# Extra matmuls of constants on TensorE in the places where it waits, in the delta layer and at the start of the local layers

## The chip, the cores and the metric

The kernel runs on all 8 cores of one Trainium2 chip: two dies of four cores. Each core computes its own 640 rows of the output, and no core talks to another. The time is that of the slowest core in microseconds (us). The kernel before takes 934.34 us (median of 3 runs, 933.29 to 936.07).

## The reference, cut to what matters

Everything is float32. A gated delta layer comes first, then six local transformer layers.

```python
x = x + delta(layernorm(x))      # 4 sequences of 1024 tokens, D = 128
x = x + local(layernorm(x))
# delta: 6 heads, DK = 128, DV = 32; q, k, v through a causal convolution over 4 tokens and silu,
# q and k normalised, then one state per head, token after token:
S = S * exp(g_t); u = (v_t - k_t S) * beta_t; S = S + k_t u; o_t = q_t S
o = o * rsqrt(mean(o * o) + 1e-5) * norm_w * silu(x @ Wg); out = o @ Wo
# local, 6 times: 16 heads of 64, windows of 32 tokens with the window before, rotary with scales;
# then a gated feed-forward part with layernorm
x = attn(shift(x)) + x
x = ffn(shift(x)) + x
```

## The kernel before

The token recurrence is computed in chunks of 128 tokens: within a chunk a triangular system is solved, between chunks the state is carried on. The delta layer runs as four blocks of code, `t = -1, 0, 1, 2` (line 374 and after), with a barrier of all engines behind each. Block t = -1 normalises the first 512 tokens. Blocks t = 0 and t = 1 (`attend`) each handle 512 tokens, four chunks `b` for 6 heads `h`. Block t = 1 also carries the state of t = 0 on and gives its output (`behind`), and block t = 2 does that alone for the tokens of t = 1. Then come the local layers, a software pipeline over 60 half tiles, whose loop index `g` begins at -8, and a final sum.

In a block that attends, TensorE does in this order: gates and 14 projections `proj(n)` into banks 0 to 3 (line 563), each waiting for ScalarE's `tap_ready` of four projections ago; from n = 10 on behind each the *key sums* of one head (`key_sums`, line 544: four products with a single column of ones that sum the squares of the keys); the last two heads' key sums behind the loop; the cumulated gates (line 701); the decays (line 592), four matmuls per head; the transposed values (lines 713 and 714); key products (line 601). From these VectorE forms the matrices, and solves the 32x32 blocks by substitution (`substitute`, lines 1290 and 1293) in two groups of three heads, g = 0 and g = 1, of 15 steps j each. Meanwhile TensorE sums the squares of the queries (`query_sums`, line 586), forms the query products (line 610) and transposes the keys (`turn_k`, line 619). The solved blocks go through DRAM and come back as `tc`; then the *join* (`JOIN_ORDER`: PART, JOINED and WHOLE_W steps, lines 634 to 689) puts blocks of 32 together to 64 and 128, with TensorE, VectorE and ScalarE in turn. The block ends with `u0` (line 762).

The carried state is one chain per chunk (`with_state` L466, VectorE's `take_w` L1157, `turn_u` L492, ScalarE's `take_u` L793, `next_state` L499, VectorE's `take_state` L1167). In block t = 1 it lies between the projections, in block t = 2 it is all there is, followed by output and norm (lines 444, 450, 456, 436).

Of the kernel before, what the change touches and what calls it, by code (L numbers as in the profile page):

```python
# [18 lines left out]
NB = 4  # L19
# [44 lines left out]

NORM_AFTER = ((JOINED, TO_64, 0), (PART, TO_128, 0), (JOINED, TO_128, 0))
# [38 lines left out]

TURNS = ((A_TURN, -3), (K_TURN, 0), (Q_TURN, 0), (P_TURN, -1))
# [77 lines left out]
def delta_layer(nc, sbuf, names, p, y, msk, ident, ones, cst, c, cols, room_a, prefetch,  # L183
# [7 lines left out]
    with ExitStack() as ctx:  # L191
# [116 lines left out]
        def at_block(n):  # L308
# [26 lines left out]
        lb_ready, eye_ready, solved, th_zeroed, th_spread, joined, p1_zeroed = names(  # L335
            "lb_ready", "eye_ready", "solved", "th_zeroed", "th_spread", "joined", "p1_zeroed")
# [9 lines left out]
        for t in range(-1, ST + 1):  # L346
# [33 lines left out]
            with nc.Block(no_gpsimd_drain=True) as block:  # L380
# [40 lines left out]
                def _(pe):  # L421
                    def turn_x():
# [87 lines left out]
                    if not attend:  # L510
# [5 lines left out]
                        if behind:  # L516
                            for b in range(NB):
                                with_state(b)
                                turn_u(b)
# [7 lines left out]
                            weighted_values(NB - 1)  # L527
                            output(0)
                            sums_o(1)
                            mean_1(0)  # L530
                            output(1)
                            variance_1(0)
                            mean_1(1)
                            variance_1(1)
                        return
# [21 lines left out]
                    for n in range(NCH):  # L557
# [19 lines left out]
                        if n >= SS_FROM:  # L577
                            key_sums(n - SS_FROM)

                    def query_sums():  # L580
                        for n in range(H1):
                            pe.wait_ge(q_sq_ready, n + 1)
# [163 lines left out]
                    pe.wait_ge(pm_ready, 1)  # L746
                    pe.wait_ge(p1_zeroed, 1)
                    pe.wait_ge(th_zeroed, 1)
                    for kind, i, g in JOIN_ORDER:
                        if (kind, i, g) == (PART, TO_32, 1):  # L750
                            pe.wait_ge(pm_ready, 4)
# [13 lines left out]
                    ins.then_inc(u0_ready, 1)  # L765

# [1332 lines left out]
```

## Time and profile before

| | us |
|---|---|
| median of 3 runs | 934.34 |
| the profiled execution | 934.17 |
| its span, slowest core (core 0) | 932.3 |
| spans of the eight cores | 920.7 to 932.3 |
| block t = 0 (core 0) | 16.8 to 150.2 |
| block t = 1 | 150.2 to 300.8 |
| block t = 2 | 300.8 to 341.9 |
| local layers and final sum | 341.9 to 932.3 |

The page of the profile begins as follows. Section 1 has busy time, share of the span and instructions of each engine; section 2 cuts the span in 40 slices of 23.3 us and gives the busy share in tenths, and in `PEclk` the clock that TensorE was granted, in tenths of full speed.

```profile
PE 808.1 (87%) x8913; PEld 581.8 (62%) x8913; DVE 697.2 (75%) x1304; ACT 569.7 (61%) x1192; POOL 429.4 (46%) x476
...
PE   4495298798378958999999999999999999999984
...
PEclk9768559759757568999999999999999999999996
```

[...]

### The profile page before, as it was taken

How to read it: one execution, taken by the hardware profiler on the slowest of the kernel's cores; microseconds unless marked ns; L12 is line 12 of the kernel's file. 1: busy time of each engine (PE TensorE's matmuls, PEld its weight loads, DVE VectorE, ACT ScalarE, POOL GpSimd, SP SyncE). 2: the span in 40 equal slices, each digit the busy share in tenths (PEclk: the TensorE clock that was granted, in tenths of full speed). 3: DMA queues.
4: the chain of work that ended last, by engine and by line, in shares of the span. 5: the costliest groups of instructions: out<-in, count | busy, mean ns of one | idle time of the engine just before them, and what ended most of it. 6: DMA issues, size and time to landing. Idle time of an engine off the chain costs nothing. (4 is left out here: it accounts for less than half of the span.)

```text
span 932.3 us, 23630 instructions; the slowest of 8 cores (920.7 to 932.3 us)
## 1 busy us (share of the span) xinstructions
PE 808.1 (87%) x8913; PEld 581.8 (62%) x8913; DVE 697.2 (75%) x1304; ACT 569.7 (61%) x1192; POOL 429.4 (46%) x476
## 2 busy tenths in 40 slices
PE   4495298798378958999999999999999999999984
PEld 2295285485368623666767777667767767777763
DVE  1768654868973258888888888888888888888753
ACT  2745244647252125677777777777778777777763
POOL 2785102966600038654645454555555454545400
PEclk9768559759757568999999999999999999999996
DMA  4001100001010332226222522252225222222210
GB/s 92 1 1 34 36 2 1 1 0 35 18 20 4 112 126 72 68 58 183 51 67 55 183 61 58 61 177 62 55 65 177 63 55 66 59 60 60 60 45 15
DMA packets 57168, 56.37 MB, mean 60 GB/s; under 512 B 22880, under 2 KB 55392, under 8 KB 56288
## 3 DMA queue, kind: packets, MB, share of 16 engines
q1 hardware_dynamic: 57056, 54.86, 22.3%
q8 instruction: 72, 1.18, 0.6%
q14 instruction: 40, 0.33, 0.1%
HBM read 21.10 MB, written 1.90 MB: 25 GB/s over the span
## 5 line engine op out<-in xcount | busy, mean ns | idle before, releaser
L1805 POOL TENSOR_TENSOR turn<-prod 128x512 f32<-128x512 f32 x120 | 152.9, 1275 | 232.3 <-DVE prod L1862 232.2
L1862 DVE TENSOR_TENSOR prod<-banks,tabs 128x1024 f32<-128x1024 f32 x120 | 146.2, 1219 | 26.2 <-PE banks L1548 25.8
L1814 POOL TENSOR_TENSOR turn<-turn,rs 128x512 f32<-128x512 f32 x120 | 122.8, 1045 | 6.9 <-ACT rs L1717 6.9
L1548 PE MATMUL banks<-w2s,y 128*128 128x512 f32 x240 | 122.9, 593 | 0.0
L1879 DVE TENSOR_REDUCE ss<-sq 128x8 f32<-128x512 f32 x120 | 81.6, 683 | 2.8
L1566 PEld LDWEIGHTS banks<-msk,turn 128*128 128x128 f32 x480 | 55.5, 140 | 43.2 <-issue 42.2
L1693 ACT ACTIVATE sq<-banks 128x512 f32<-128x512 f32 x120 | 69.6, 580 | 12.7 <-DVE prod L1862 12.6
L1566 PE MATMUL banks<-msk,turn 128*128 128x128 f32 x480 | 74.0, 277 | 3.4 <-ACT ot L1750 2.1
L1611 PEld LDWEIGHTS banks<-v,pt 128*32 128x32 f32 x1920 | 49.7, 108 | 43.1 <-ACT ot L1750 22.0
L1548 PE MATMUL banks<-act_room,y 128*128 128x512 f32 x120 | 65.9, 639 | 9.8 <-ACT sq L1693 6.4
L1245 DVE SCALAR_TENSOR_TENSOR room<-room,cw 128x512 f32<-128x512 f32 (+1 forms) x84 | 60.7, 788 | 10.6 <-issue 7.1
L1736 ACT ACTIVATE qt<-banks 128x512 f32<-128x512 f32 x60 | 35.8, 597 | 51.0 <-PE banks L1566 51.0
L1611 PE MATMUL banks<-v,pt 128*32 128x130 f32 x1920 | 66.1, 277 | 0.0
L1590 PE MATMUL banks<-kx,qt 128*32 128x128 f32 x1920 | 64.9, 276 | 0.0
L1590 PEld LDWEIGHTS banks<-kx,qt 128*32 128x32 f32 x1920 | 48.8, 109 | 18.9 <-issue 18.9
L1894 DVE COPY kx<-banks 64x512 f32<-64x512 f32 x60 | 41.7, 694 | 13.1 <-PE banks L1566 12.1
L1728 ACT ACTIVATE kx<-banks 64x512 f32<-64x512 f32 x60 | 35.1, 586 | 25.0 <-PE banks L1566 25.0
L1900 DVE TENSOR_REDUCE mx<-banks 128x8 f32<-128x512 f32 x60 | 41.2, 687 | 8.3 <-PE banks L1590 5.7
L1840 POOL MEMSET v<- 128x4160 f32 x1 | 3.6, 3570 | 93.1 <-remote 93.1
L1743 ACT ACTIVATE pt<-banks 128x512 f32<-128x512 f32 x60 | 35.8, 597 | 14.1 <-PE banks L1599 14.1
L1631 PE MATMUL banks<-ot,w2s 128*128 128x128 f32 x320 | 42.6, 276 | 1.5 <-ACT ot L1750 1.5
L1913 DVE TENSOR_TENSOR att<-banks,rc 128x512 f32<-128x512 f32 x60 | 41.5, 692 | 2.1
(228 smaller groups left out, 1851.6 us busy)
## 6 DMA issues: line engine op xcount, KB each, us to landing
v<-v_tok SPq DMA_DIRECT2D x360, 65.0 KB, 2.0
w2s<-in_weights SPq DMA_DIRECT2D x4, 2713.5 KB, 13.1
v<-v_tok SPq DMA_DIRECT2D x236, 32.5 KB, 1.8
act_room<-in_weights SPq DMA_DIRECT2D x1, 2713.5 KB, 11.7
act_room<-in_weights SPq DMA_DIRECT2D x1, 2048.0 KB, 9.7
w1s<-in_w SPq DMA_DIRECT2D x1, 966.0 KB, 8.7
lower<-room SPq DMA_DIRECT2D x12, 64.0 KB, 1.8
sub_a<-lower SPq DMA_DIRECT2D x4, 192.0 KB, 3.0
```

Of the source, the lines that this page charges most:

```text
L1245: ins = v.scalar_tensor_tensor(dst, pre[0:m, n % PRE, s.start + tap:tap + C], cw[0:m, n, tap:tap + 1], dst, ALU.mult, ALU.add)
L1548: pe.matmul(a_bank(n), shifted(y, t), w[t // MT % WSLOTS][:, at:at + 512], start=True, stop=True).then_inc(proj_done, 1)
L1566: last = pe.transpose(turn_bank[:, i * P:(i + 1) * P], src[:, i * P:(i + 1) * P], ident)
L1590: last = pe.matmul(sc[n * WIN:(n + 1) * WIN, i * P:(i + 1) * P], qt[:, j, n * WIN:(n + 1) * WIN], keys, start=False, stop=True, skip_group ...
L1611: last = pe.matmul(pv[n * WIN:(n + 1) * WIN, i // 2, i % 2 * 2:i % 2 * 2 + 2, :], pt[:, s % 2, i, n * WIN:(n + 1) * WIN], v2[:, h, n, :, i ...
L1631: last = pe.matmul(out_bank, w[t // MT % WSLOTS][:, at:at + P], ot[:, s % 3, i, :], start=(h == 0 and i == 0), stop=(h == 1 and i == UP - 1))
L1693: a.activation(sq[:, r % 2, :, :].rearrange("p h d -> p (h d)"), a_bank(3 * s + kind), ACT.Square)\
L1805: gp.tensor_tensor(turn[:, r % ROTS, :, :].rearrange(halves, s=2), prod[:, r % 2, 0, :, :].rearrange(halves, s=2), prod[:, r % 2, 1, :, :] ...
L1814: gp.tensor_tensor(turn[:, r % ROTS, :, :], turn[:, r % ROTS, :, :], along(rs[:, s % 2, kind, :], DH), ALU.mult).then_inc(rot_done, 1)
L1862: v.tensor_tensor(prod[:, r % 2, :, :, :], a_bank(n).rearrange("p (h d) -> p h d", h=HU).unsqueeze(1) .to_broadcast([P, 2, HU, DH]), tabs[ ...
L1879: v.tensor_reduce(ss[:, s % 2, kind, :], sq[:, r % 2, :, :], AX.X, ALU.add).then_inc(red_done, 1)
L1894: v.tensor_copy(kx[HI, s % 2 * UP:(s % 2 + 1) * UP, 1, at:at + NW, :], turn_bank[HI, :].rearrange("p (i n k) -> p i n k", i=UP, n=NW))\
```

## The change

A helper `keep_busy` issues one f32 matmul of two constant matrices into a bank that nobody reads at that time. It waits for nothing itself; as TensorE works in order, it stands in front of whatever comes next. With 512 columns it is two passes of 512, with 256 columns (`SECOND`) two passes of 256. There are 89 of them: 37 in block t = 0, 31 in t = 1, 15 in t = 2 and 6 in the local layers.

```diff
+OCCUPIED_STEPS = ((0, 10), (0, 11), (0, 12), (0, 13), (1, 2), (1, 5), (1, 8), (1, 11))
+OCCUPIED_AFTER = {(PART, TO_32, 0): 1, (JOINED, TO_32, 0): 1, (PART, TO_64, 0): 3, (PART, TO_32, 1): 3}
+OCCUPIED_FIRST = {-2: 5, -1: 1}
+def keep_busy(pe, bank, msk, cols=C):
+    pe.matmul(bank[:, 0:cols], msk[:, M_MEAN, :], msk[:, 0:NB, :].rearrange("p i n -> p (i n)")[:, 0:cols],
+              start=True, stop=True)
+                    def occupy(bank, cols=C):
+                        keep_busy(pe, bank, msk, cols)
...
                         if behind:
                             for b in range(NB):
                                 with_state(b)
+                                if b == NB - 1:
+                                    pe.wait_ge(qe_done, NB - 1)
+                                idle_bank = p[6] if b < NB - 1 else p[2]
+                                occupy(idle_bank, SECOND)
                                 turn_u(b)
...
                                     next_state(b)
+                                    occupy(idle_bank, SECOND)
...
+                            for _ in range(2):
+                                occupy(p[2])
...
                         if n >= SS_FROM:
                             key_sums(n - SS_FROM)
+                        if n >= PRE:
+                            if n == PRE:
+                                pe.wait_ge(gates_taken, 2)
+                            occupy(p[4], SECOND if behind else C)
...
                     def query_sums():
+                        if not behind:
+                            pe.wait_ge(a_ready, 1)
                         for n in range(H1):
+                            if not behind:
+                                occupy(p[2], SECOND)
...
                     for h in range(NCH - SS_FROM, H1):
                         key_sums(h)
-
+                        occupy(p[4])
+
+                    occupy(p[4])
...
                     pe.wait_ge(kt_ready, H1)
-                    pe.wait_ge(pm_ready, 1)
+                    for g, j in OCCUPIED_STEPS:
+                        pe.wait_ge(solve_step, (2 * HALF - 3) * g + 2 * (j + 1))
+                        occupy(p[1])
+                    pe.wait_ge(pm_ready, 2)
...
                             (first_products, second_products, whole_w)[kind](h, i)
+                        for _ in range(OCCUPIED_AFTER.get((kind, i, g), 0)):
+                            occupy(p[6], SECOND)
...
                     ins.then_inc(u0_ready, 1)
+                    for n in (1, 4):
+                        pe.wait_ge(wt_taken, n)
+                        occupy(p[0])
...
                             if g and j == 5:
                                 weigh_queries(0)
+                            if g and j == 10:
+                                weigh_queries(4)
...
-                    weighed_after = {(JOINED, TO_32, 0): range(1, 4), (PART, TO_32, 1): range(4, H1)}
+                    weighed_after = {(JOINED, TO_32, 0): range(1, 4), (PART, TO_32, 1): range(5, H1)}
...
                     half(project_queries, g + 2)
+                    for _ in range(OCCUPIED_FIRST.get(g, 0)):
+                        keep_busy(pe, p[3], msk)
                     half(values, g - 2)
```

VectorE's substitution now counts its steps in a semaphore of its own (`solve_step`), for which TensorE waits, and VectorE weighs head 4's queries inside the second group's solve instead of in the join. In block t = 2 more such matmuls of 256 columns stand between the parts of the output and norm.

TensorE, block t = 0, from the eleventh projection to the cumulated gates (L563 projection, L544 key sums, L701 cumulated gates), before:

```order
L563 MATMUL banks<-xn,w1s 128x131 x3
L544 MATMUL banks<-msk,at 128x1 x4
L563 MATMUL banks<-xn,w1s 128x131
L544 MATMUL banks<-msk,at 128x1 x4
L563 MATMUL banks<-xn,w1s 128x131
L544 MATMUL banks<-msk,at 128x1 x4
L563 MATMUL banks<-xn,w1s 128x131
L544 MATMUL banks<-msk,at 128x1 x12
L701 MATMUL banks<-t,msk 128x24 x3
```

and now, from the second head's key sums on (L570 key sums, L589 projection, L737 cumulated gates, L130 the extra matmul):

```order
L570 MATMUL banks<-msk,at 128x1 x4
L130 MATMUL banks<-msk 128x512
L589 MATMUL banks<-xn,w1s 128x131
L570 MATMUL banks<-msk,at 128x1 x4
L130 MATMUL banks<-msk 128x512
L589 MATMUL banks<-xn,w1s 128x131
L570 MATMUL banks<-msk,at 128x1 x4
L130 MATMUL banks<-msk 128x512
L570 MATMUL banks<-msk,at 128x1 x4
L130 MATMUL banks<-msk 128x512
L570 MATMUL banks<-msk,at 128x1 x4
L130 MATMUL banks<-msk 128x512 x2
```

Behind the second head's key sums, six extra matmuls of 512 columns now stand ahead of the cumulated gates.

TensorE, block t = 2, one chunk of the state's chain and the first part of the next (L466 with_state and weighted values, L492 turn_u, L499 next_state), before:

```order
L466 MATMUL banks<-wt,state 32x128 x6
L466 MATMUL banks<-act_room,state 32x128 x6
L492 MATMUL banks<-msk,kb 128x128
L492 MATMUL banks<-msk,kb 128x64
L466 MATMUL banks<-pm,u 32x128 x6
L499 MATMUL banks<-u,kd 128x32 x6
```

and now (L479 for L466, L505 for L492, L512 for L499):

```order
L479 MATMUL banks<-wt,state 32x128 x6
L479 MATMUL banks<-act_room,state 32x128 x6
L130 MATMUL banks<-msk 128x256
L505 MATMUL banks<-msk,kb 128x128
L505 MATMUL banks<-msk,kb 128x64
L479 MATMUL banks<-pm,u 32x128 x6
L512 MATMUL banks<-u,kd 128x32 x6
L130 MATMUL banks<-msk 128x256
```

One extra matmul of 256 columns stands ahead of the transposes, and one behind the next state.

TensorE at the start of the local layers, before (L1548 projections, L1566 transposes):

```order
L1548 MATMUL banks<-act_room,y 128x512 x8
L1566 MATMUL banks<-msk,turn 128x128 x4
```

and now (L1595 and L1613):

```order
L1595 MATMUL banks<-act_room,y 128x512 x2
L130 MATMUL banks<-msk 128x512 x5
L1595 MATMUL banks<-act_room,y 128x512 x3
L130 MATMUL banks<-msk 128x512
L1595 MATMUL banks<-act_room,y 128x512 x3
L1613 MATMUL banks<-msk,turn 128x128 x4
```

Five stand behind the first two projections, one behind the fifth.

## Rows read from the trace of the kernel before

**Rows 1.** The view of the cores: span and mean granted clock.
```profile
core 0: 932.3 us, clock 0.880
```

**Rows 2.** Stretches of core 0: length; busy time (count) by engine; granted clock; DMA share; GB/s.
```profile
35.70:63.00 27.30, 18.89 (x85) 18.30 (x86) 18.00 (x29) 10.61 (x28) 25.65 (x50) 0.50 0.01 2
...
94.00:138.10 44.10, 27.50 (x701) 23.32 (x702) 27.16 (x95) 14.80 (x42) 2.04 (x3) 0.50 0.10 20
...
302.00:325.90 23.90, 22.56 (x168) 16.38 (x168) 6.61 (x19) 3.85 (x11) 0.00 (x0) 0.50 0.29 104
329.30:346.30 17.00, 11.35 (x18) 4.36 (x17) 8.76 (x16) 5.61 (x11) 4.37 (x2) 0.50 0.13 45
...
356.60:925.00 568.40, 551.23 (x6350) 390.51 (x6350) 474.07 (x805) 415.25 (x834) 284.93 (x263) 0.99 0.30 77
```

**Rows 3.** Timeline of TensorE, t = 0: start us, us, line, tiles, count, idle before, releaser.
```profile
47.27 1.86 PE L544 MATMUL banks<-msk,at 128*128 128x1 f32 x8 [4.36 <-POOL at L1024]
...
51.72 5.12 PE L544 MATMUL banks<-msk,at 128*128 128x1 f32 x24
56.70 1.45 PE L701 MATMUL banks<-t,msk 128*128 128x24 f32 x6
57.98 5.33 PE L592 MATMUL banks<-msk,kb 128*128 128x128 f32 x24
...
67.72 2.84 PE L592 MATMUL banks<-msk,kb 128*128 128x128 f32 x24
```

**Rows 4.** Timeline of ScalarE, t = 0, exponents of the decays.
```profile
63.26 1.55 ACT L883 ACTIVATE pm<-banks 128x512 f32<-128x512 f32 x3
```

**Rows 5.** Timeline of TensorE and VectorE, start of the local layers.
```profile
342.14 3.78 PE L1548 MATMUL banks<-act_room,y 128*128 128x512 f32 x4 [3.41 <-DVE y L1947]
350.92 5.49 PE L1548 MATMUL banks<-act_room,y 128*128 128x512 f32 x6 [5.00 <-ACT sq L1693]
...
358.35 1.98 PE L1548 MATMUL banks<-act_room,y 128*128 128x512 f32 x4 [0.58 <-ACT sq L1693]
...
354.74 1.23 DVE L1862 TENSOR_TENSOR prod<-banks,tabs 128x1024 f32<-128x1024 f32 x1 [2.02 <-PE banks L1548]
```

**Rows 6.** Timeline of TensorE, t = 1, from the last state to the decays.
```profile
184.44 0.86 PE L466 MATMUL banks<-wt,state 128*32 128x128 f32 x10 [3.00 <-DVE state L1167]
...
197.63 5.28 PE L544 MATMUL banks<-msk,at 128*128 128x1 f32 x24
...
204.05 5.47 PE L592 MATMUL banks<-msk,kb 128*128 128x128 f32 x24
```

**Rows 7.** Timeline of TensorE and ScalarE where t = 0 ends and t = 1 starts.
```profile
144.24 3.40 PE L762 MATMUL banks<-tt,vb 128*32 128x128 f32 x48
...
147.67 1.07 ACT L984 ACTIVATE u0t<-banks 128x512 f32<-128x512 f32 x2 [2.73 <-PE banks L762]
...
155.93 0.60 ACT L838 ACTIVATE room<-banks 128x512 f32<-128x512 f32 x1 [4.45 <-PE banks L563]
```

**Rows 8.** Timelines of TensorE and VectorE, chain of the state, t = 1 and t = 2.
```profile
178.18 1.42 PE L499 MATMUL banks<-u,kd 128*128 128x32 f32 x12
...
306.33 0.85 PE L466 MATMUL banks<-wt,state 128*32 128x128 f32 x10 [0.45 <-DVE state L1167]
...
309.88 2.77 PE L499 MATMUL banks<-u,kd 128*128 128x32 f32 x12
...
305.92 0.35 DVE L1167 TENSOR_TENSOR state<-state_decayed,banks 128x192 f32<-128x192 f32 x1 [3.32 <-PE banks L499]
...
312.69 0.35 DVE L1167 TENSOR_TENSOR state<-state_decayed,banks 128x192 f32<-128x192 f32 x1 [2.27 <-PE banks L499]
```

**Rows 9.** Timelines of TensorE and VectorE, start of the join, t = 0.
```profile
105.03 1.47 PE L634 MATMUL banks<-tc,at 32*32 32x16 f32 x96 [16.05 <-DVE tc L1335]
...
112.61 1.47 PE L634 MATMUL banks<-tc,at 32*32 32x16 f32 x94 [2.15 <-DVE tc L1335]
...
112.15 0.70 DVE L1335 STREAM_TRANSPOSE tc<-tc 128x128 f32<-128x128 f32 x3 [1.36 <-DMA tc<-inverse]
```

More of the change, by code:

```diff
@@ L334, in delta_layer @@
             "q_ready", "k_sq_ready", "k_ss_ready", "q_sq_ready", "rk_ready")
-        lb_ready, eye_ready, solved, th_zeroed, th_spread, joined, p1_zeroed = names(
-            "lb_ready", "eye_ready", "solved", "th_zeroed", "th_spread", "joined", "p1_zeroed")
+        lb_ready, eye_ready, solve_step, solved, th_zeroed, th_spread, joined, p1_zeroed = names(
+            "lb_ready", "eye_ready", "solve_step", "solved", "th_zeroed", "th_spread", "joined", "p1_zeroed")
         (vb_ready, bex_ready, kb_ready, kd_ready, wt_ready, wt_taken, u0_ready,
@@ L524, in _ @@
                                     next_state(b)
+                                    occupy(idle_bank, SECOND)
                                 if b * P == SPLIT:
                                     sums_o(0)
+                            occupy(p[2], SECOND)
                             weighted_values(NB - 1)
+                            occupy(p[2], SECOND)
                             output(0)
                             sums_o(1)
+                            occupy(p[2], SECOND)
                             mean_1(0)
+                            occupy(p[2], SECOND)
                             output(1)
                             variance_1(0)
+                            occupy(p[2], SECOND)
                             mean_1(1)
+                            occupy(p[2], SECOND)
                             variance_1(1)
+                            for _ in range(2):
+                                occupy(p[2])
                         return
@@ L750, in _ @@
                         if (kind, i, g) == (PART, TO_32, 1):
-                            pe.wait_ge(pm_ready, 4)
+                            pe.wait_ge(pm_ready, 5)
                         for h in groups[g]:
                             (first_products, second_products, whole_w)[kind](h, i)
+                        for _ in range(OCCUPIED_AFTER.get((kind, i, g), 0)):
+                            occupy(p[6], SECOND)
                         if ahead and (kind, i, g) in NORM_AFTER:
@@ L1289, in substitute @@
                         a_half, t_half = halves_of(sub_a[g]), halves_of(sub_t[g])
-                        link(v.tensor_tensor(part, a_half[:, :, j + 1:HALF, j:j + 1].to_broadcast(shape),
-                                             t_half[:, :, j:j + 1, 0:j + 1].to_broadcast(shape), ALU.mult))
+                        link_solve(v.tensor_tensor(part, a_half[:, :, j + 1:HALF, j:j + 1].to_broadcast(shape),
+                                                   t_half[:, :, j:j + 1, 0:j + 1].to_broadcast(shape), ALU.mult))
                         rest = t_half[:, :, j + 1:HALF, 0:j + 1]
@@ L1338, in _ @@
                     half = P // 2
+                    link_solve = linker(v, solve_step)
                     for g, heads in enumerate(groups):
@@ L1348, in _ @@
                             if j + 2 < HALF:
-                                link(ins)
+                                link_solve(ins)
                         ins.then_inc(solved, 1)
-                    weighed_after = {(JOINED, TO_32, 0): range(1, 4), (PART, TO_32, 1): range(4, H1)}
+                    weighed_after = {(JOINED, TO_32, 0): range(1, 4), (PART, TO_32, 1): range(5, H1)}
                     for kind, i, g in JOIN_ORDER:
```

1 line of the change is left out of this document (added).

## The prediction

> **What bounds the kernel now.** I read the cores first [rows 1]: core 0 is the slowest, and its mean clock of 0.880 says that TensorE spends over a tenth of the time at the lower of its two clocks. Then I read the stretches between changes of the clock [rows 2]. In the local layers, 568 of the 932 us, the clock is 0.99 and TensorE is busy for 551.23 us: nothing is to be had there. The 0.50 stretches all lie in the delta layer and in the first steps after it. In them TensorE also has much to do: in the key sums and decays of t = 0 (35.7 to 63.0) and of t = 1, in the joins (94.0 to 138.1, and the like in t = 1), in the chain of the state in t = 2 (busy 22.56 of 23.90 us). There a doubled clock is worth something, and the question is whether the extra matmuls bring it and what they cost until it is there. So third came TensorE's timeline in these stretches [rows 3, 6, 8, 9], with what ends its waits.
>
> [...]
>
> [...]
>
> **Block t = 1, key sums: +5 us.** The same, with extras of 256 columns in the loop. TensorE waits 3.00 us for the state until 184.44 [rows 6] and is then the one waited for until the decays end at 209.5. Behind that wait stand three of 256 columns and three of 512: 3 x 0.86 + 3 x 1.71 = 7.7 us at the low clock. The clock falls later or rises earlier for a part (two extras together ahead of the cumulated gates, and projections of 512 columns here): -2.4, from half of the decays' 2.6 and a state product at 1.00. Ends: +7.7, and -2 if the clock is high throughout (half of what the decays would save and a little more, the rest then waiting for VectorE's convolution).
>
> **Ends of the blocks: +0.5 and -1.5.** Two extras of 512 columns now stand behind `u0`. It ends at 147.64 and ScalarE's copies at 148.74 [rows 7]; the extras end at 147.64 + 1.72 = 149.36, so the barrier is later by about 0.5 us, twice. But block t = 1 then starts with the clock up. Before, ScalarE got its first projection at 155.93, after 4.45 us of waiting; gates and projection are six passes of 512, and if four or five of them ran low, that is up to 5 x 0.43 = 2 us. Net for the start of t = 1 -1.5; for t = 2 +0.5, its gain being in the next term.
>
> **Block t = 2: -10.5 us.** A chunk's step is 312.69 - 305.92 = 6.77 us, of which TensorE waits 0.45 [rows 8]. `next_state` takes 2.77 us at 0.50 and 1.42 at 1.00. If all 6.32 us of TensorE shrink so, 3.24 + 0.45 remain, and the extra ahead of the transposes (0.43) and what ScalarE and VectorE no longer hide (0.2) come on top: 4.3 us, 2.4 less. The other extra lies in the 0.45 us of the state's wait. The first chunk was partly at 1.00: -1.2. The third carries output sums too: -2.7, the last about -1.7, as VectorE's gating takes over. That is 1.2 + 2.4 + 2.7 + 1.7 = 8. In the tail (329.3 to 346.3 at 0.50, TensorE busy 11.35 us [rows 2], 3.8 of it already the local layers' [rows 5]) 7.6 us of matmuls halve, less the extras and what overlaps: -2.5. The two of 512 columns at the end hide behind the last ScalarE and VectorE steps (2 us). At the low clock all this is the other way round: seven extras in the chunks x 0.86, four more on the way, and 1.3 at the end, together about +7.5. I take the high clock: the block now starts with it up, and this chain feeds TensorE with 128 columns at a time.
>
> **Start of the local layers: -2 us.** TensorE idles 5.00 us until 350.92, then three projections take 5.49 us at 0.50, and VectorE waits 2.02 us for one [rows 5]. Five extras fill the idle time: 5 x 0.86 = 4.3. With the clock up, VectorE's wait nearly goes: -1.8. At the low clock they would take 8.6 us and delay the projections by about 3.
>
> **Query sums, solve, joins: 0.** The query extras of t = 0 lie beside ScalarE's logarithms, for which TensorE waits there. The eight in the solve lie in 16.05 us of idleness [rows 9]; the last can delay the first join products by 0.3 us, which does not matter: the second group's blocks come back by DMA at 112.15, and that sets the join. There the five extras before 112.61 and three behind cost up to 2.3 us a block at the low clock, and head 4's weighing adds 0.3 (0.7 in t = 1) to the solve. Against it stands a piece of the join at 1.00. Behind 113 TensorE is the bound of the join (it was busy for 27.50 of the 44.10 us at 0.50 [rows 2]), but with small tiles and no extras, so I expect the clock back at 0.50 for most of it. Ends -1.5 and +2.3 a block; I take 0.
>
> **Sum.** 8 + 5.3 - 1.5 + 0.5 - 10.5 - 1.8 = 0.0 us. The profiled execution took 934.17 us, next to the median of 934.34, so: 934 us. What t = 2 gives back, the key sums take.
>
> **The rivals.**
> - *The clock stays up through the key sums too.* [...] Against it: the unfilled 4.36 us and the key sums' own record at 0.50. Price: -0.6 for 8, -2 for 5.3, and -1.5 for each join: 934.2 - 8.6 - 7.3 - 3.0 = 915.
> - *Slower: the chain of t = 2 runs low with its extras.* Its place is each chunk's step. At 0.50 the extras are 1.7 us a chunk, all but 0.45 of it on the path, and the stretch from 302.0 to 325.9 ran low although TensorE was almost always busy [rows 2]: that speaks for this rival. It decides if the clock is at 0.50 in the second chunk. +7.5 for -10.5: 952.
> - *The joins take the extras on the path.* For it: low clock in both, and DMA-bound only until 112.15. 2 x (2.3 + 0.5): 940.
> - *The extras do not do what they say*, since constants or idle banks change nothing for the clock: key sums + 10.3 + 7.7, blocks' ends + 3 x 1.5, t = 2 + 7.5, start + 3: 967. [...]
>
> **How the numbers follow.** About 0.3% (3 us) is what a measurement tells from no change. The forecast has 0.46, with its own range of 929 to 940: of this 0.14 lies below 931.5, 0.18 within, 0.14 above 937.1. The clock up throughout 0.34, wholly faster. t = 2 low 0.11, the joins 0.07, no effect 0.02, all slower. Faster 0.48, same 0.18, slower 0.34. The range that leaves out 2 in 10: 914 to 945.
>
> **What would show it.** TensorE's record at 47 to 67 us: key sums at 1.7 us a head and cumulated gates at about 67 show the first term right, at 57 wrong. Decays of t = 1 ending near 212 (right) or 205 (wrong), counted from the block's start. Clock 1.00 from the start of t = 2 on and state steps of 4.3 us; 8.5 us would be the slower rival. VectorE's wait of 2.02 us in the local layers gone. The forecast is wrong if either the clock keeps high where GpSimd is waited for, or falls in t = 2.

## The result: slower by one per cent, and the profile after

The changed kernel takes 943.82 us (median of four executions; lowest 942.53), the kernel before on the same chips 934.4. The ratio is 1.0095 with a 95% interval of 1.0071 to 1.0119, or +8.9 us. In some executions the cores of a die are disturbed (one of these four took 1022.84 us): the ratios, and the times of the experiments below, leave those out.

The view of the cores, kernel after (core: span, mean granted clock; two rows of eight):
```profile
core 2: 941.1 us, clock 0.916
...
core 6: 923.9 us, clock 0.938
```
TensorE has more clock than before (core 0 had 0.880, [rows 1]), and the kernel is slower. The slowest core and the fastest are 17.2 us apart; before, the eight spans lay between 920.7 and 932.3. The time is the slowest core's, so I read core 2.

The stretches of core 2 after (length; busy time and count of PE, PEld, DVE, ACT, POOL; granted clock; DMA share; GB/s):
```profile
17.00:45.00 28.00, 21.16 (x58) 10.68 (x58) 18.92 (x37) 18.20 (x37) 19.70 (x41) 0.94 0.03 10
45.00:66.70 21.70, 19.82 (x57) 13.62 (x58) 11.77 (x18) 5.10 (x14) 19.01 (x38) 0.50 0.00 1
...
189.00:220.40 31.40, 28.32 (x122) 20.22 (x122) 19.68 (x24) 10.32 (x17) 22.69 (x32) 0.60 0.00 1
...
275.40:316.80 41.40, 41.04 (x798) 35.14 (x798) 21.84 (x71) 16.18 (x48) 0.00 (x0) 0.57 0.06 12
323.40:355.40 32.00, 28.00 (x242) 18.27 (x242) 13.76 (x38) 10.19 (x24) 0.21 (x1) 1.00 0.31 110
```
Compare [rows 2]: t = 2 (last row) is at 1.00 throughout, but the key sums of t = 0 are at 0.50 (second row), those of t = 1 at 0.60 (third) and the join of t = 1 at 0.57 (fourth), although TensorE is busy 41.04 of 41.40 us in that join. TensorE's timeline of core 2, key sums of t = 0 and t = 1, and two steps of the state in t = 2, as [rows 3, 6, 8]:
```profile
46.88 1.87 PE L570 MATMUL banks<-msk,at 128*128 128x1 f32 x8 [4.12 <-POOL at L1068]
48.61 2.05 PE L130 MATMUL banks<-msk 128*128 128x512 f32 x2
...
58.16 1.71 PE L570 MATMUL banks<-msk,at 128*128 128x1 f32 x8
59.73 2.05 PE L130 MATMUL banks<-msk 128*128 128x512 f32 x2
61.58 1.71 PE L570 MATMUL banks<-msk,at 128*128 128x1 f32 x8
63.14 3.76 PE L130 MATMUL banks<-msk 128*128 128x512 f32 x4
66.70 1.31 PE L737 MATMUL banks<-t,msk 128*128 128x24 f32 x6
67.84 5.06 PE L626 MATMUL banks<-msk,kb 128*128 128x128 f32 x24
...
216.88 3.76 PE L130 MATMUL banks<-msk 128*128 128x512 f32 x4
220.44 1.31 PE L737 MATMUL banks<-t,msk 128*128 128x24 f32 x6
...
327.83 0.52 PE L479 MATMUL banks<-wt,state 128*32 128x128 f32 x10
...
332.31 0.52 PE L479 MATMUL banks<-wt,state 128*32 128x128 f32 x10
```
L130 is the extra matmul. The wait for GpSimd is still there (4.12 us), the extras behind it take their low-clock time, and the cumulated gates (L737) start at 66.70, against 56.70 in core 0 before. A step of the state takes 332.31 - 327.83 = 4.48 us instead of 6.77.

Lengths of the stages in us. Each is the difference of two starts of the named matmuls, where each start is the median over the eight cores of the profiled execution:

| stage | before | after | key + late | after less joins' |
|---|---|---|---|---|
| t=0 key sums to gates | 16.3 | 26.5 | 26.5 | 26.5 |
| t=0 gates to key products | 7.9 | 7.2 | 5.2 | 7.6 |
| t=0 key products to join | 40.1 | 40.6 | 40.1 | 40.7 |
| t=0 join to `u0` | 39.2 | 38.6 | 38.6 | 38.1 |
| `u0` to next block, each | 6.0 | 6.7 | 6.7 | 6.7 |
| t=1 start to key sums | 28.1 | 27.7 | 27.9 | 28.8 |
| t=1 key sums to gates | 24.2 | 30.2 | 27.0 | 26.3 |
| t=1 gates to key products | 8.2 | 5.3 | 6.5 | 5.1 |
| t=1 key products to join | 45.8 | 45.7 | 45.5 | 45.7 |
| t=1 join to `u0` | 37.4 | 40.7 | 37.4 | 36.8 |
| t=2 | 41.2 | 32.0 | 32.0 | 32.0 |

The last two columns are experiments told below. Such medians are not the slowest core's path, so the columns don't add up to the times, and where cores fall into two groups a median says little (the key sums of t = 1 take 24.6 us in one core of the changed kernel and 31.4 in another): for the joins, the ranges over the cores are given below.

### The profile page after: what moved, and what is told of

Its sections match the earlier page's. It is cut to its first block and busy times, and to the rows that moved or that the text cites. A ratio compares the mean times of both kernels' runs of the same rounds, so it can differ in the third digit from the quotient of the medians.

```text
span 941.1 us, 23988 instructions; the slowest of 8 cores (923.9 to 941.1 us)
## 1 busy us (share of the span) xinstructions
PE 862.6 (92%) x9091; PEld 602.8 (64%) x9091; DVE 697.4 (74%) x1304; ACT 569.8 (61%) x1192; POOL 429.3 (46%) x476
## 5 line engine op out<-in xcount | busy, mean ns | idle before, releaser
L1595 PE MATMUL banks<-w2s,y 128*128 128x512 f32 x240 | 122.9, 593 | 0.0
L130 PE MATMUL banks<-msk 128*128 128x512 f32 (+1 forms) x178 | 95.0, 648 | 18.1 <-DVE sub_t L1337 6.5
L1613 PEld LDWEIGHTS banks<-msk,turn 128*128 128x128 f32 x480 | 55.6, 140 | 41.2 <-issue 40.4
L1613 PE MATMUL banks<-msk,turn 128*128 128x128 f32 x480 | 73.9, 277 | 2.0 <-DVE kx L1943 1.3
L1595 PE MATMUL banks<-act_room,y 128*128 128x512 f32 x120 | 62.8, 611 | 4.9 <-ACT sq L1742 3.1
L1785 ACT ACTIVATE qt<-banks 128x512 f32<-128x512 f32 x60 | 35.8, 597 | 51.3 <-PE banks L1613 51.3
L130 PEld LDWEIGHTS banks<-msk 128*128 128x128 f32 x178 | 37.1, 239 | 45.9 <-DVE sub_t L1337 15.7
L1943 DVE COPY kx<-banks 64x512 f32<-64x512 f32 x60 | 41.7, 694 | 12.1 <-PE banks L1613 11.1
L1949 DVE TENSOR_REDUCE mx<-banks 128x8 f32<-128x512 f32 x60 | 41.2, 687 | 8.3 <-PE banks L1637 5.6
L1792 ACT ACTIVATE pt<-banks 128x512 f32<-128x512 f32 x60 | 35.8, 597 | 14.9 <-PE banks L1646 14.8
```

The lines of the kernel that those rows point to most:

```text
L130: pe.matmul(bank[:, 0:cols], msk[:, M_MEAN, :], msk[:, 0:NB, :].rearrange("p i n -> p (i n)")[:, 0:cols], start=True, stop=True)
L1595: pe.matmul(a_bank(n), shifted(y, t), w[t // MT % WSLOTS][:, at:at + 512], start=True, stop=True).then_inc(proj_done, 1)
L1613: last = pe.transpose(turn_bank[:, i * P:(i + 1) * P], src[:, i * P:(i + 1) * P], ident)
L1943: v.tensor_copy(kx[HI, s % 2 * UP:(s % 2 + 1) * UP, 1, at:at + NW, :], turn_bank[HI, :].rearrange("p (i n k) -> p i n k", i=UP, n=NW))\
```

## The experiments

For short: *key* are the extras among the key sums; *late* those at the blocks' ends, in t = 2 and at the local start; *joins'* those in the joins, with head 4's weighing that their bank needs; *loop* those behind projections 4 to 9; *rest* those in the query sums and the solve, with the weighing. The ratios are to the kernel before on the same chip, 932.8 to 933.7 us (934.4 for "all").

| kernel | ratio, 95% interval | us against before |
|---|---|---|
| key alone | 1.0128 (1.0102 to 1.0153) | +11.9 |
| key alone, half width | 1.0090 (1.0068 to 1.0111) | +8.4 |
| key alone, only in t = 1 | 1.0029 (1.0016 to 1.0042) | +2.7 |
| late alone | 0.9891 (0.9866 to 0.9916) | -10.2 |
| late, one extra at a block's end | 0.9888 (0.9866 to 0.9910) | -10.4 |
| only those of t = 2 | 0.9953 (0.9939 to 0.9967) | -4.4 |
| joins' alone | 1.0019 (0.9987 to 1.0051) | +1.8 |
| loop and rest, no weighing | 0.9992 (0.9979 to 1.0005) | -0.7 |
| key + late | 0.9994 (0.9981 to 1.0008) | -0.6 |
| key + late + loop | 1.0008 (0.9988 to 1.0028) | +0.7 |
| key + late + rest | 1.0006 (0.9991 to 1.0021) | +0.6 |
| key + late + joins' | 1.0050 (1.0030 to 1.0070) | +4.7 |
| all but joins' | 1.0047 (1.0032 to 1.0062) | +4.4 |
| all | 1.0095 (1.0071 to 1.0119) | +8.9 |

**All but key (first experiment).** The loop keeps only `if PRE <= n < SS_FROM`, and behind it
```
                     for h in range(NCH - SS_FROM, H1):
                         key_sums(h)
-                        occupy(p[4])
-                    occupy(p[4])
```

> The changed kernel without its extra matmuls among the key sums (ten in the loop and behind it in t = 0 and t = 1 that stand at or behind the first key sums). Theory A (they are paid at the clock of 0.50, on the path): in t = 0 the cumulated gates come at 57 us instead of 66.7, in t = 1 some 8 us less, together -17 to -19 us: 943.8 - 18 = 926 us, about 8 us faster than the kernel before. Theory B (their cost is only the 13 us that were forecast, the rest of the loss being in the joins and the barriers): 930 us. Theory C (they are what keeps the clock up for what follows, and the loss lies in the joins): not below 936 us.

Two executions, 926.8 and 929.7 us, too few for an interval: 14 to 17 us below the changed kernel. A or B, not C. It is also only some 5 us better than the kernel before, where the late extras alone (below) give 10.2: some other part costs about 5 us.

**Key alone.** `keep_busy` and `occupy` in the kernel before, and only those lines that the first experiment took out.

> The kernel before with nothing but the extra matmuls among the key sums of t = 0 and t = 1. Theory A (paid at 0.50 on the path, nothing given back): +10.3 us in t = 0 and about +8 in t = 1: 952 us. Theory B (a part is given back by decays at the high clock): +13 us, 947 us. Theory C (they carry a high clock into what follows): 940 us or less. Cumulated gates of t = 0 at 66 to 67 us under A and B.

944.9 us, +11.9. The gates of t = 0 come at 66.3 to 66.9 on all cores. The total is B's: of the 10.3 + 7.7 = 18.0 us that the extras take at 0.50, 6.1 are given back.

**Late alone.**

> The kernel before with the extra matmuls of t = 2, of the end of blocks t = 0 and t = 1 and of the start of the local layers, none elsewhere. Theory A: the block t = 2 takes 32.0 us instead of 41.3 on core 0, the local layers start 3 us better, the barriers cost 2 x 0.6, the start of t = 1 gives 1.5: about -11 us, 923 us. Rival (the cores differ in when their clock changes; those that ran t = 2 at the high clock already before gain nothing, and one of them becomes the slowest): -5 us, 929 us.

922.2 us, -10.2: theory A. Block t = 2 takes 32.0 us on every core at a clock of 1.00, as in the changed kernel. **This version beats both.**

**The waits filled.** The changed kernel, and in the loop
```
+                            if not behind:
+                                for _ in range({10: 1, 11: 5}.get(n, 0)):
+                                    occupy(p[4])
                             key_sums(n - SS_FROM)
```

> The changed kernel with more extra matmuls of 512 columns where it waits: one ahead of the first and five ahead of the second head's key sums in t = 0 (where TensorE waits 1.36 and 4.12 us for GpSimd), three ahead of the last chunk's state in t = 1 (where it waits 3.08 us). Theory D (the clock falls because of these idle waits and not because of the key sums themselves): the granted clock stays 1.00 through the key sums and decays, extras and key sums cost half: in t = 0 cumulated gates at 57 to 58 us, -9 us and -2.5 in the decays, in t = 1 -7: 943.8 - 18 = 926 us. Theory E (matmuls of one column let the clock fall whatever stands ahead of them, and half their time is theirs): the clock falls a few us later, and the time is 940 to 944 us, at worst 947 if the six fillers are late.

932.9 us (ratio 1.0004, 0.9987 to 1.0021): some 9 below the changed kernel by the ratios, nothing against before, and between D's 926 and E's 940. TensorE of core 5 in t = 0, timeline and stretches:
```profile
42.59 4.46 PE L130 MATMUL banks<-msk 128*128 128x512 f32 x10
47.37 1.05 PE L570 MATMUL banks<-msk,at 128*128 128x1 f32 x8 [0.33 <-POOL at L1074]
...
57.54 0.74 PE L743 MATMUL banks<-t,msk 128*128 128x24 f32 x6
58.12 2.92 PE L632 MATMUL banks<-msk,kb 128*128 128x128 f32 x24
...
63.98 2.29 PE L641 MATMUL banks<-act_room 128*128 128x128 f32 x9 [1.23 <-ACT pm L933]
...
47.30:57.50 10.20, 10.13 (x56) 7.30 (x57) 7.33 (x15) 2.20 (x8) 9.83 (x23) 1.00 0.01 2
```
The wait of 4.12 us shrinks to 0.33 and the shorter one ahead of it (1.36 us in core 2 of the changed kernel) to 0.26, the clock stays at 1.00, the gates come at 57.5. So with its waits left open, t = 0 paid the 10 us. The two waits were filled together; which of them counts, this run doesn't tell. What is then late is ScalarE: TensorE waits 1.23 us for the exponents, and t = 0 gains nothing beyond the repair. In t = 1 three fillers were too few: the clock over its key sums was 0.72 to 0.84, and in five cores the gates come 28.0 to 29.1 us behind them, not 24.2. The joins' extras were still in, and in the slowest core (5) the two joins took 42.4 and 41.4 us.

**Joins' alone.** `occupy(p[6], SECOND)` by `OCCUPIED_AFTER`, and `weigh_queries(4)` in the solve.

> The kernel before with nothing but the extra matmuls in the joins (1, 1, 3 and 3 of 256 columns) and head 4's weighing moved into the solve, which they need. Theory F (the joins of t = 0 and t = 1 run at 0.50 and take the extras behind the DMA's return on the path, as in t = 1 of the changed kernel, where the join took 3 to 4 us more): +1 us in t = 0, +3 in t = 1: 937 us. Theory G (the join is slow only because its phase came later, behind the long key sums, and the extras are hidden): within 1 us of the kernel before, 933 us. Theory H (they keep the clock up for the join): 930 us or less.

934.1 us, +1.8, the interval holds 1: the time leaves F and G undecided. The stages speak for F. The join of t = 1 takes 39.3 to 41.4 us in all eight cores, where it took 36.4 to 38.6 before; in t = 0 it takes 41.5 to 41.7 in four cores, 35.8 to 38.2 in the others (38.6 to 39.8 before). At the start of t = 2 the kernel is 3.9 us behind the one before in the mean of its cores. Block t = 2 gives 3.8 back: 34.2 to 39.5 us instead of 34.9 to 42.4, as more of it is at the high clock. Core 0, which took 41.3 us at 0.56 before:
```profile
305.20:344.70 39.50, 31.15 (x212) 19.72 (x212) 13.81 (x38) 10.33 (x24) 0.19 (x1) 0.61 0.25 89
```

**Loop and rest alone.**

> The kernel before with the extra matmuls that stand beside waits only: those behind projections 4 to 9, those in the query sums of t = 0 and the eight in the solve; none in the key sums, the joins, at the ends of blocks, in t = 2 or in the local layers. Forecast on record: 0 us, since all lie in idle time: 933 us. Theory F' (the one without key sums was 5 us slower than the late extras alone, and a part of it is here: the start of t = 1 to the key sums and the solve took some 1 us more each): +2 us, 935 us.

932.8 us, -0.7: hidden, as forecast.

**Those of t = 2 alone.**

> The kernel before with the extra matmuls of t = 2 alone, none at the ends of blocks and none in the local layers. Theory A (the chain holds a high clock by its own extras once it is up, wherever it rose): block t = 2 at 32 to 34 us instead of 41 in the median core, local start no later: -8 us, 925 us. Rival (without the extras at the block's end the chain starts at 0.50 and its first chunks take the extras at the low clock): 38 us for the block, -3 us, 930 us.

928.9 us, -4.4. Stretch of t = 2 in its slowest core (7), and of the same block in the slowest of "late alone" (5):
```profile
300.30:339.90 39.60, 35.59 (x243) 23.21 (x243) 13.78 (x38) 10.23 (x24) 0.23 (x1) 0.78 0.25 89
```
```profile
301.80:333.80 32.00, 28.01 (x243) 18.27 (x243) 13.77 (x38) 10.21 (x24) 0.23 (x1) 1.00 0.31 110
```
Without an extra ahead of the barrier the block takes 35 to 40 us in five cores and 32 in three. Both theories are half right, and the rival's cores set the time.

**Late, and t = 0's wait filled.**

> The kernel before with the late extras (ends of blocks, t = 2, start of the local layers), and in t = 0 one extra matmul of 512 columns ahead of the first and five ahead of the second head's key sums, where TensorE waits for GpSimd, none among the key sums. Theory D (idle waits make the clock fall, the key sums alone don't): key sums at 0.9 us a head, cumulated gates at 53 us, decays 2.8 us; then ScalarE's exponents at about 63 hold what follows, so at most 1 us better than the late extras alone: 922 us. Theory E (key sums of one column let it fall): the clock falls within the key sums, decays 5.3 us, 923 us. The time hardly tells them apart, the granted clock at 50 to 63 us does.

922.4 us, ratio 0.9903 (0.9870 to 0.9936), as late alone. The clock was the question. Core 6, timeline and stretches:
```profile
49.06 0.95 PE L570 MATMUL banks<-msk,at 128*128 128x1 f32 x8
...
51.30 2.81 PE L570 MATMUL banks<-msk,at 128*128 128x1 f32 x24
...
55.33 5.61 PE L623 MATMUL banks<-msk,kb 128*128 128x128 f32 x24
...
47.00:54.00 7.00, 7.00 (x50) 5.71 (x48) 5.56 (x12) 1.58 (x6) 6.75 (x16) 0.98 0.01 2
54.00:61.00 7.00, 6.91 (x32) 6.50 (x32) 5.28 (x8) 1.47 (x5) 6.94 (x10) 0.51 0.00 0
```
The fillers lift the clock (core 6: 0.50 from 33.7 to 47.3, then 1.00) and the key sums run at 0.95 us a head; then it falls at 54, behind 7.00 us in which TensorE was never idle. It falls at 50.8 to 54.2 in all eight cores. That is theory E: here the key sums by themselves did not hold the clock. With an extra to each head beside them it held ("the waits filled").

**Key + late.** The edits of the second and third experiment together.

> The kernel before with the extra matmuls among the key sums and the late ones together (the second and the third experiment in one kernel). Theory I (parts add up): 933.0 + 11.9 - 10.2 = 934.7 us. Theory J (long key sums push t = 1 out of step with what the late extras would gain, and cores drift apart, so together they cost more than the sum): 938 us or more; then the excess of the whole change over the sum of its parts lies between these two. Under I it lies with the joins.

932.5 us, -0.6. Theory I, and more: it is 2.3 us less than the two parts measured alone add up to (+11.9 - 10.2 = +1.7), which is within their intervals. So the loss is not there.

**All but joins'.** The changed kernel less
```
-                        for _ in range(OCCUPIED_AFTER.get((kind, i, g), 0)):
-                            occupy(p[6], SECOND)
```

> The changed kernel without its extra matmuls in the joins; head 4's weighing stays in the solve. Theory F (in t = 1 the join runs at 0.50 and takes them on its path, 3 to 4 us in the slowest core): the join of t = 1 goes from 41 back to 37.5-38 us and the time to 939.5 us or less. Theory J (the excess comes from the key sums and the late extras meeting, not from the joins): 942 us or more.

937.4 us, +4.4: theory F. The joins' extras cost 8.9 - 4.4 = 4.5 us. TensorE in the join of t = 1, core 0, which is low in both kernels; first the changed one:
```profile
272.77 1.48 PE L668 MATMUL banks<-tc,at 32*32 32x16 f32 x96
274.18 1.22 PE L130 MATMUL banks<-msk 128*128 128x256 f32 x2
...
276.74 1.22 PE L130 MATMUL banks<-msk 128*128 128x256 f32 x2
...
279.31 2.93 PE L130 MATMUL banks<-msk 128*128 128x256 f32 x6
282.17 1.48 PE L668 MATMUL banks<-tc,at 32*32 32x16 f32 x96
283.58 2.93 PE L130 MATMUL banks<-msk 128*128 128x256 f32 x6
...
272.80:314.10 41.30, 40.94 (x798) 35.04 (x797) 21.82 (x71) 16.19 (x48) 0.00 (x0) 0.57 0.06 12
```
and without the joins' extras:
```profile
275.14 1.48 PE L668 MATMUL banks<-tc,at 32*32 32x16 f32 x96
...
281.31 1.48 PE L668 MATMUL banks<-tc,at 32*32 32x16 f32 x96 [2.03 <-DVE tc L1377]
...
284.73 0.21 PE L711 MATMUL banks<-room,tc 32*32 32x32 f32 x1 [1.07 <-issue]
...
275.10:310.70 35.60, 32.41 (x782) 29.89 (x782) 21.81 (x71) 16.18 (x48) 0.00 (x0) 0.59 0.07 14
```
Five extras (1.15 + 1.15 + 2.86 us between the starts) stand ahead of the second group, for which TensorE would have waited 2.03: it starts 282.17 - 272.77 = 9.4 instead of 6.2 us into the join, +3.2. The three behind it are 2.5 us, as much as the rest of the join is longer. The join takes 41.3 instead of 35.6 us, +5.7, and TensorE is busy throughout.

At first this is so in every core. In t = 1 the second group starts 9.1 to 9.4 us into the join in all eight cores, 6.2 to 6.7 without the joins' extras; in t = 0 8.5 to 10.2, 7.8 to 8.6 without. From there the cores part: in t = 1 the rest takes 31.5 to 32.0 us in five cores, and 28.5 to 28.7 in the three that have the high clock for a part of it (0.68 or 0.69 over the join, 0.57 to 0.62 in the five); without the extras 29.3 to 30.5. By the start of t = 2 the extras have cost 3.9 us in the mean of the cores.

**Key alone at half width.** 256 columns for 512, 128 for 256.

> The kernel before with the extra matmuls among the key sums at half their width (256 columns in t = 0, 128 in the loop of t = 1 and 256 behind it). Theory A (what they cost is their own time at 0.50): in t = 0 the cumulated gates come 6 x 0.86 = 5.1 us later than before instead of 10.3, and all in all half of the 11.9 us: 939 us. Rival (they cost by number, as each starts after a change of weights and is a filling of its own, 0.3 us of it fixed): t = 0 + 6.5, 941 us. Rival (they cost by what they do to the clock behind them, not by their time): the stages after the key sums change and t = 0's gates come as they did, 934 us.

941.7 us, +8.4: more than half of 11.9. The gates of t = 0 come 5.2 us later, as A says, but cumulated gates to key products takes 7.7 us, as before (7.9). The extras' own time at the low clock would be 6 x 0.86 + 3 x 0.43 + 3 x 0.86 = 9.0 us, nearly all paid; at full width it would be 18.0, of which 11.9 are paid. Width costs, and gives some of it back. The time is that of the rival that counts the extras by number (941), but its 6.5 us in t = 0 were not seen.

**Key alone, only in t = 1.**

> The kernel before with the extra matmuls among the key sums in t = 1 only. Forecast on record for these: +5.3 us, 938.3 us. Theory K (they stand close enough to raise the clock for cumulated gates, decays and products, as in the run with key extras alone, where the decays of t = 1 took 4.6 us instead of 6.9): +2 to +3 us, 935.5 us; and t = 0 alone then holds 9 to 10 of the 11.9 us. Rival (the clock stays at 0.50 in the slowest core): +7.7 us, 940.7 us.

936.0 us, +2.7: theory K. In core 5 the key sums ran low until 208, then:
```profile
204.28 3.76 PE L130 MATMUL banks<-msk 128*128 128x512 f32 x4
207.83 0.86 PE L720 MATMUL banks<-t,msk 128*128 128x24 f32 x6
208.53 2.92 PE L607 MATMUL banks<-msk,kb 128*128 128x128 f32 x24
```
The decays take 2.92 us, not 5.47 [rows 6]. t = 0 alone holds the other 11.9 - 2.7 = 9.2 us.

**Key + late + loop.**

> The kernel of the ninth experiment (key-sum extras and late extras) plus the extra matmuls behind projections 4 to 9. Theory L (they hold the clock up until 42 to 45 us instead of 33 to 36 in t = 0, where TensorE waits anyway; the fall then comes inside the key sums' stretch, and the rise comes later too, at 71 to 72 us, behind the decays, instead of 66 to 67): decays 6.6 us instead of 4.5 in most cores, the like in t = 1, so +3 to +5 us: 936 to 937 us. Theory M (the solve or the weighing does it): 932.5 us as without them.

933.4 us, +0.7, or 1.3 over key + late: less than theory L's 3 to 5, within the intervals' reach of nothing. Decays of t = 0 at the high clock are indeed rarer (from gates to key products five cores take 7.7 us or more, where three did in key + late), but those of t = 1 are at 1.00 in all cores and take 2.92 us.

**Key + late + rest.**

> The kernel of the ninth experiment plus the extra matmuls of the query sums (t = 0) and of the solve, and head 4's weighing in the solve. Theory M (the weighing lies on the path of both solves, 0.7 us each, and the clock's next fall and rise come at worse places for the join): +1.4 to +4 us, 934 to 936.5 us. Theory L (the projections' extras do it): +0.7 us at most, 933 us.

933.3 us, +0.6, or 1.2 over key + late, as much as the weighing's two places could explain.

**Key + late + joins'.**

> The kernel of the ninth experiment plus the joins' extra matmuls and the weighing that they need. Theory F (a join at 0.50 takes eight extras of 256 columns on its path, in t = 1 up to 5.7 us in the slowest cores, as 41.3 against 35.6 us between the changed kernel and the one without them): 937 us, join of t = 1 at 41 to 43 us in the slowest cores. Theory N (the joins are slow only where the projections' or the solve's extras have shifted the clock): as alone, +1 to +2 us, 934 us.

938.3 us, ratio 1.0050: 5.2 over key + late, theory F. In the slowest core (5) the join of t = 1 takes 39.9 us, less than the 41 to 43 expected, so a part of the loss lies elsewhere. The join of t = 0 is longer too (36.1 to 42.3 us, mean 38.8, against 36.4 to 38.7, mean 37.5). At the start of t = 2 the cores are 3.9 us behind those of key + late in the mean, and t = 2 takes 32.0 us with and without.

**Late, one extra at a block's end.** `for n in (1,):` instead of `for n in (1, 4):`.

> The kernel of the third experiment (late extras alone, 922.2 us) with one extra matmul of 512 columns at the end of blocks t = 0 and t = 1 instead of two. If the second one is only on the barrier's path: 2 x 0.4 to 0.7 us less, 921 us, the time from the last product to the next block 6.0 to 6.3 us instead of 6.7. If it is what keeps the clock up into the next block: the start of t = 1 or the first chunks of t = 2 at 0.50 in some cores and 924 to 928 us.

922.6 us, as with two: the end takes 6.0 instead of 6.7 us, and t = 2 runs at 32.0 in all cores. One is enough for the clock of t = 2. It is not for t = 1, whose start up to the key sums takes 28.0 to 30.7 us, 26.4 to 28.0 with two; that takes the 2 x 0.7 us again.

## Why the prediction was wrong, point by point

The forecast was no change, 934 us; the kernel takes 943.8, at the upper edge of the range given (914 to 945).

- **The step that failed: "Query sums, solve, joins: 0".** It stands at +5 for the joins' extras (4.5 when taken from the whole, 5.2 when added to key + late) and +1 each, hardly told from nothing, for the loop and for the rest. The argument was that "the second group's blocks come back by DMA at 112.15, and that sets the join" [rows 9]. That is t = 0, and even there the extras outlast the wait of 2.15 us: with them the second group starts 1.1 us later into the join in the mean of the cores, and the join takes 39.2 instead of 37.9 us. I carried the argument over to t = 1 without reading that block's own rows. Kernel before, core 0, TensorE and VectorE:
```profile
257.23 1.48 PE L634 MATMUL banks<-tc,at 32*32 32x16 f32 x96 [15.42 <-DVE tc L1335]
...
264.23 1.48 PE L634 MATMUL banks<-tc,at 32*32 32x16 f32 x96 [0.69 <-DVE tc L1335]
...
263.78 0.69 DVE L1335 STREAM_TRANSPOSE tc<-tc 128x128 f32<-128x128 f32 x3
```
Here VectorE turns the second group's blocks with no wait for the DMA (in t = 0 that wait is there in all eight cores, 1.34 to 2.65 us; in t = 1 three cores have none and the others 0.23 to 1.36), and TensorE waits 0.69 us for it, 2.03 in the changed kernel without the joins' extras. The five extras take 5.2. The sum was too low as well: eight extras at 0.86 us are 6.9 at the low clock, less the wait of 2.15 some 4.7 a block, and the 2.3 given as the upper end counts only the five ahead of the second group. The rival *the joins take the extras on the path*, with 940 us and a chance of 0.07, was the one that came.
- **Key sums.** Right in the main: the clock is down behind GpSimd's wait, stays down (0.50 until 66.70 although no gap is left behind 46.88), the extras are on the path. When it falls was less well told. In the kernel before it fell at 35.7 in core 0, with that wait from 42.91 to 47.27, and at 32.9 to 35.7 over the cores: not in the wait. In the changed kernel it falls 0 to 2.3 us into that wait in seven cores and 1.2 us ahead of it in core 2 (at 41.6); with the key extras alone it falls at 32.6 to 35.4, long before it. The price of the extras was right: a head's key sums and one extra take 61.58 - 58.16 = 3.42 us, twice 1.71, and the gates are 10.0 us later. t = 0: 8 forecast, 9.2 measured (11.9 less the 2.7 of t = 1). The forecast had the rise behind the last two extras; it came there in two of the eight cores of the changed kernel, in the others behind 70 us, so that the decays of core 2 took 5.06 us. t = 1: 5.3 forecast, 2.7 measured; there I had credited half of the decays' gain, and the decays ran wholly at 1.00 (2.92 us) behind the pair of wide extras in seven of eight cores. Together 11.9 for 13.3.
- **Block ends, t = 2, local start.** -1.5, +0.5, -10.5 and -1.8 make -13.3; measured -10.2. The steps took 4.48 us for the 4.3 forecast and the start of t = 1 gained 1.7 us (26.4 instead of 28.1 in "late alone"). Short was t = 2: 41.2 to 32.0, -9.2, and in two cores it had taken 35 us already; and the local layers: core 0, from which the -1.8 was read, needed 590.2 us for them, the other seven 585.5 to 587.4, and with the late extras all need 585.3 to 587.8. VectorE's wait of 2.02 us [rows 5] is gone: in core 2 of the changed kernel its first product follows the casts at once.
```profile
362.32 1.17 DVE L1911 TENSOR_TENSOR prod<-banks,tabs 128x1024 f32<-128x1024 f32 x1
```
- Measured in one kernel, key + late is -0.6, where those terms of the sum make 0.0. That is partly luck: the two misses above, -1.4 and +3.1, have opposite signs, and the 1.7 us that they leave were not seen when the parts stood together.
- **Whether the clock stays up.** The forecast's reason against it was a row: the key sums are busy and low. The eighth experiment agrees with the row: 7.00 busy of 7.00 us at 0.98, and the clock fell. With wide extras beside the key sums and the waits filled, the clock did stay up in t = 0 (1.00 from 47.30 to 57.50 in core 5). That is what the rival *The clock stays up through the key sums too* supposed, at 915 us and a chance of 0.34. It brought 933, since in t = 0 ScalarE is late next (1.23 us), in t = 1 the clock still fell (0.72 to 0.84 over the key sums), and the joins, for which the rival had -1.5 each, took 36.7 to 42.4 us (36.4 to 39.8 before).
- **What isn't settled.** Key + late (-0.6), the joins' (+5.2), loop (+1.3) and rest (+1.2) add up to +7.1, with the weighing in two of them; the whole is +8.9. The 1.8 us left are within the intervals. That the joins' extras cost about 5 us beside the late ones and only 1.8 alone has its reason in t = 2: in all three pairs of kernels that differ by them the cores are 3.9 us behind in the mean when t = 2 starts, and alone t = 2 gives 3.8 of it back, while with the late extras it takes 32.0 us either way. Why some cores have the high clock in the later part of the join of t = 1 and others not is open.

## What to carry to other kernels

An extra matmul for the clock was free here only inside a wait that it didn't outlast, at the low clock's price (1.71 us for 512 columns, 0.86 for 256): those of loop and rest alone cost nothing (932.8 us, -0.7), while in the join of t = 1 five took 5.2 us where TensorE would have waited 2.03, and cost 3.2. And it had to stand ahead of the wait that it was to fill: the six behind GpSimd's wait in t = 0 brought the gates 10.0 us later, and six more ahead of that wait and the one before it cut it from 4.12 to 0.33 us and had the gates at 57.5 instead of 66.7. Read that wait in every block in which the extra runs: TensorE waited 2.15 us for the second group in t = 0, 0.69 at the same line in t = 1 (kernel before, core 0). Best here was the chain at the low clock in which everything waits for TensorE (t = 2, from 41.2 to 32.0 us), with one extra ahead of the barrier so that the chain starts at the high clock; these and the other late extras alone take the kernel from 933 to 922.2 us. And a part measured alone can look cheap because a later stage pays for it (the joins' extras: +1.8 alone, +5.2 beside key + late): measure it beside the parts that it will stand with.

## What the runs showed of the hardware

- Between two changes the granted clock was 0.50 or 1.00, in every core of every run. The decays of three heads (24 matmuls of 128 columns in the trace) took 5.47 us at 0.50 (before, core 0, t = 1) and 2.92 at 1.00 ("key alone, only in t = 1", core 5). Before, core 0 was at 0.50 behind the delta layer too: until 346.3, from 349.8 to 356.6, and from 916.4 to the end (TensorE busy 7.33 of 15.90 us).
- In core 6 of "late, and t = 0's wait filled", behind a stretch of key sums of a single column with two projections of 131 columns between them, the clock fell although TensorE was never idle (7.00 of 7.00 us busy at 0.98, then 0.51), while the same key sums with one matmul of 512 columns to each head ran at 1.00 for 10.2 us (core 5 of "the waits filled").
- Those same key sums and extras did not bring a low clock up: in core 2 of the changed kernel TensorE was busy with them from 46.88 to 66.70, 19.82 of 19.82 us, at 0.50 all the time. The rise came at 72.3, within the decays of 128 columns (67.84 to 72.90).
- The cores of one execution part ways: in the changed kernel the clock rose ahead of the decays of t = 0 in two cores and behind them in six (5.1 or 7.3 to 7.8 us from gates to key products). Extras can help most cores and still cost time: with the joins' extras alone, the median of the cores' spans was 926.0 us against 927.5 before, and the time 934.1 against 933.0.
- With one or two extra matmuls ahead of the barrier ("late, one extra at a block's end", "late alone"), block t = 2 was at 1.00 throughout in all eight cores and took 32.0 us; with its own extras but none ahead of the barrier it was at 0.78 to 0.90 in five of the eight and took 34.9 to 39.5.
